# Attention plus mixture of experts: queries and keys channels-first in four 32-row strips, fp32 scores

## The chip, the cores and the metric

One NeuronCore of a Trainium2 chip runs the program. The metric is the device time of one execution in microseconds (us). Three executions of the kernel before took 228.99, 229.08 and 229.48 us, a median of 229.08. One more execution was recorded by the profiler; its span, from the first to the last instruction, is 227.5 us.

## What is computed

The input is 4 sequences of 256 tokens with 256 channels, normalised per token. Attention has 16 heads of 16 channels with rotary embedding and a causal mask; a mixture of 8 experts (the best 2 of 8, 176 hidden units each) and one shared expert is fed by the same normalised input; all is added to the input.

```python
q = (xn @ Wq + bq).reshape(B, S, H, D); k, v alike       # B 4, S 256, H 16, D 16
q, k = _apply_rope(q, cos, sin), _apply_rope(k, cos, sin)
scores = einsum('bshd,bthd->bhst', q, k) / sqrt(D)       # causal, then softmax
out = x + einsum('bhst,bthd->bshd', attn, v) @ Wo + bo + moe(xn)
```

## The kernel before

The program is written engine by engine, each engine's instructions in the order in which they stand, with semaphores between them. It has three stages.

**Projection** (lines 291 to 333, 391 to 468, 597 to 677 and 837 to 871). The 1024 tokens are taken in 8 tiles of 128. TensorE transposes a tile of normalised input (`x_turn`, L843) and multiplies it in fp32 with the weights of q, k, v and gate (`first_product`, L849: 512 and 264 columns); tokens lie on the 128 partitions of the result. VectorE adds the bias (L641), multiplies by the cosines (L650) and adds the half that GpSimd multiplied by the sines (L603). Each fp32 value of q and k is then split into three bf16 parts by ScalarE and GpSimd (`part0`, `rest`, `part1`, `part2`), VectorE lays the parts into 8 slots of 16 channels per head (`fill_slots`, L615 and L616), TensorE turns the 128 slot channels of every head onto the partitions (`stack`, L868), and VectorE and ScalarE copy the result out of PSUM (L620, L404). A score is then one bf16 matmul with 128 contracted rows. The loop over the tiles runs with a lag of three tiles.

**Attention** (lines 345 to 371, 471 to 518, 623 to 627, 744 to 799, 891 to 1000 and 1080 to 1101). A unit is one group of 4 heads of one sequence; there are 16. For each unit TensorE first computes queries by keys (`max_scores`, L902 for the mask, L906), VectorE reduces them to the maximum of each row (`row_max`, L626, three reductions of 512 elements), GpSimd splits the maxima into three bf16 parts, TensorE turns them (`top_turn`, L917) and ScalarE writes them into a spare slot of the stacked queries (`top_turned`, L422). Then TensorE computes keys by queries with the maximum subtracted inside the matmul (`scores`, L973), ScalarE takes the exponential (L478, 768 elements), GpSimd clears what the mask forbids (`select`, L350), and TensorE multiplies with v (`weighted`, L989, fp32). The four heads of a unit go to four different strips of 32 output partitions there. Once per sequence the products are copied out, turned back (`rows_back`, L999), divided by their sums (`attended`, L760 and L764) and turned again for the output projection (`att_turn`, L1012). Maxima run three units ahead of scores. The gate of the experts (about forty small VectorE instructions) and the weight norms are threaded between the units.

**Experts** (lines 801 to 833 and 1023 to 1122). 26 steps of `up`, `spread` and `down`; the first `up` stands ahead of the last attention work. This stage is not edited apart from its entry.

TensorE runs an fp32 matmul as two passes, and the trace records each pass as a matmul of its own: `weighted` issues 8 matmuls per unit and 16 are recorded.

Of the kernel before, what the change touches and what calls it, by code (L numbers as in the profile page):

```python
# [5 lines left out]
P = 128  # L6
TOKENS, DIM = 1024, 256
# [5 lines left out]
STRIP = 32  # L13
SLOTS = 8
TOPS = 6
STACK = SLOTS * HD
# [9 lines left out]
PARTS = 3  # L26
CWC = EXPERTS + 1
UNITS_A = BATCH * GROUPS
MAXES = 3
AHEAD = 3  # L30
# [4 lines left out]
SPARE = SEQ + P  # L35
SQW = 5
# [4 lines left out]
FIRST_ROWS = 2  # L41
NEG = -1e30
ATT_BANK = (4, 5, 4, 6)
LAG = 3

# [4 lines left out]
def moe_attention_block(nc, x, wqkvg, bqkv, wo, bo, gate_b, w13, w2, cosines, sines, ident, identb, causal,  # L50
                        tie, rows_of, out):
    with ExitStack() as ctx:  # L52
# [13 lines left out]
        q_st = sb("q_st", [P, HEADS, TOKENS], BF16)  # L66
        k_st = sb("k_st", [P, HEADS, TOKENS], BF16)
        v_pad = sb("v_pad", [P, TILES, HEADS, STRIP])
        att_t = v_pad[:, 0:TILES // 2].rearrange("p t h d -> p (t h d)").rearrange("p (k t) -> p k t", k=KT2)
        top = sb("top", [P, TILES, HEADS])  # L70
        top_r = sb("top_r", [P, TILES, HEADS])
        slots_more = sb("slots_more", [P, HEADS * STACK])
        att = sb("att", [P, TILES, DIM])

        top_p = att[:, :, 0:GROUPS * STRIP // 2].bitcast(BF16).rearrange("p t (g c) -> p t g c", g=GROUPS)
        w_qkvg = sb("w_qkvg", [P, KT2, QKVG])
        o_t = w_qkvg[:, :, :].rearrange("p k n -> p (k n)")[:, 0:GROUPS * SEQ].rearrange("p (g t) -> p g t", g=GROUPS)
# [3 lines left out]
        b_qkv = sb("b_qkv", [P, 3 * DIM])  # L81
# [3 lines left out]
        sin_s = sb("sin_s", [P, 2, 2, HD // 2])  # L85
# [9 lines left out]
        rsum = sb("rsum", [P, 2, HEADS])  # L95
# [12 lines left out]
        work = sb("work", [P, 2 * GROUPS * GH * 384])  # L108
        taken = [0]

        def carve(words):
            a = taken[0]
            taken[0] += words
            assert taken[0] <= 2 * GROUPS * GH * 384
            return work[:, a:a + words]

        xn = carve(3 * DIM).rearrange("p (r d) -> p r d", r=3)
        xt = carve(2 * KT2 * P).rearrange("p (r k t) -> p r k t", r=2, k=KT2)
        qk_s = carve(2 * 2 * DIM).rearrange("p (r d) -> p r d", r=2)
        rot1 = carve(2 * 2 * DIM).rearrange("p (r d) -> p r d", r=2)  # L120
        rot2 = carve(2 * 2 * DIM).rearrange("p (r d) -> p r d", r=2)
        qk_r = carve(2 * 2 * DIM).rearrange("p (r h d) -> p r h d", r=2, d=HD)
        qk_rest = carve(2 * 2 * DIM).rearrange("p (r h d) -> p r h d", r=2, d=HD)
        slots = [at.bitcast(BF16).rearrange("p (h n d) -> p h n d", h=2 * HEADS, n=SLOTS)
                 for at in (carve(HEADS * STACK), carve(HEADS * STACK), slots_more[:, :])]
        taken[0] = 0
        p_t = carve(2 * GROUPS * GH * 384).rearrange("p (r g i c) -> p r g i c", r=2, g=GROUPS, i=GH)
# [11 lines left out]
        qkv_in = sem("qkv_in")  # L139
        late_in = sem("late_in")  # L140
        experts_in = sem("experts_in")
        ones_set = sem("ones_set")
# [5 lines left out]
        centered = sem("centered")  # L148
# [13 lines left out]
        qk_ready = sem("qk_ready")  # L162
        vg_ready = sem("vg_ready")
        qk_done = sem("qk_done")
        v_done = sem("v_done")
        z_done = sem("z_done")
        rot1_done = sem("rot1_done")
        rot2_done = sem("rot2_done")
        roped = sem("roped")
        part0_done = sem("part0_done")  # L170
        rest_done = sem("rest_done")
        part1_done = sem("part1_done")
        part2_done = sem("part2_done")
        slots_done = sem("slots_done")
        st_ready = [sem(f"st_ready{n}") for n in range(2)]
        st_done = [sem(f"st_done{n}") for n in range(2)]
        top_steps = sem("top_steps")
        top_done = sem("top_done")
# [14 lines left out]
        ot_ready = sem("ot_ready")  # L193
        ot_done = sem("ot_done")
        o_ready = sem("o_ready")
        sums_done = sem("sums_done")
        att_done = sem("att_done")
        at_ready = sem("at_ready")
        at_done = sem("at_done")
        a_ready = sem("a_ready")  # L200
# [12 lines left out]
        def stack_bank(i, n):  # L213

            return 2 if n == 1 and i >= TILES - LAG else 6


        tail_max = {(5, 0): (0,), (5, 1): (1,), (6, 0): (2,), (6, 1): (3, 4), (7, 0): (5, 6), (7, 1): (7, 8)}

        def max_cut(n):  # L220

            u, r = divmod(n, MAXES)
            b, g = divmod(u, GROUPS)
            if r == 0:
                return b, 0, g * GH, GH, P, 4 + n % 2
            return b, 1, g * GH + 2 * (r - 1), 2, SEQ, 4 + n % 2

        def squares(j):

            words = 2 * KT2 * P // 2  # L230
            if j < 8:
                at = slots_more[:, j * words:(j + 1) * words]
            elif j < 11:
                at = b_qkv[:, (j - 8) * words:(j - 7) * words]
            else:
                at = w_qkvg[:, :, :].rearrange("p k n -> p (k n)")[:, GROUPS * SEQ + (j - 11) * words:GROUPS * SEQ + (j - 10) * words]
            return at.bitcast(BF16).rearrange("p (n k t) -> p n k t", n=2, k=KT2)

        def on_pool(j):

            return j < EARLY or (j - EARLY) % 2 == 0

# [10 lines left out]
        def _(sp):  # L253
# [5 lines left out]
            sp.dma_start(w_qkvg[:, :, :], wqkvg).then_inc(w_in, 16)  # L259
            sp.dma_start(id_b[:, :], identb).then_inc(late_in, 16)  # L260
            sp.dma_start(b_o[:, :], bo.partition_broadcast(P)).then_inc(late_in, 16)
            sp.dma_start(b_g[:, :], gate_b.partition_broadcast(P)).then_inc(late_in, 16)
            sp.dma_start(mask[:, :], causal).then_inc(late_in, 16)
            sp.dma_start(tie_s[:, :], tie.partition_broadcast(P)).then_inc(late_in, 16)
            sp.dma_start(w_o[:, :, :], wo.rearrange("(k p) n -> p k n", p=P)).then_inc(late_in, 16)
            sp.dma_start(w_13[:, :, :, :], w13).then_inc(experts_in, 16)
            sp.dma_start(w_2[:, :, :], w2).then_inc(experts_in, 16)
            sp.dma_start(pick[:, :], rows_of).then_inc(experts_in, 16)
            for n in range(TILES // 2):
# [5 lines left out]
        def _(pool):  # L275
# [4 lines left out]
            pool.memset(top_p[:, :, :, PARTS * GH:], 0.0).then_inc(pads_set, 1)  # L280

            for ring in slots:
                pool.memset(ring[:, :, TOPS, :], 0.0).then_inc(pads_set, 1)
            pool.wait_ge(pads_set, 6)
            for ring in slots:
                for i in range(GH):
                    pool.memset(ring[:, HEADS:, TOPS, :].rearrange("p (g i) d -> p i g d", i=GH)[:, i, :, PARTS * i:PARTS * (i + 1)],
                                -1.0).then_inc(pads_set, 1)
            pool.wait_ge(ln_set, 1)
            for i in range(FIRST_ROWS):  # L290
                pool.tensor_scalar(xn[:, i, :], xin[:, i, :], lnt[:, 1, i:i + 1], lnt[:, 0, i:i + 1],
                                   ALU.add, ALU.mult).then_inc(norm_done, 1)

            def rest(i):

                pool.wait_ge(part0_done, i + 1)
                if i >= 2:
                    pool.wait_ge(part2_done, i - 1)
                pool.tensor_tensor(qk_rest[:, i % 2], qk_r[:, i % 2], slots[i % 3][:, :, 0, :], ALU.subtract).then_inc(rest_done, 1)

            def part2(i):
                pool.wait_ge(part1_done, i + 1)
                pool.tensor_tensor(slots[i % 3][:, :, 2, :], qk_rest[:, i % 2], slots[i % 3][:, :, 1, :],
                                   ALU.subtract).then_inc(part2_done, 1)
# [864 lines left out]
```

## Time and profile before

| | us |
|---|---|
| median of three executions | 229.08 |
| span of the profiled execution | 227.5 |
| VectorE busy | 174.3 |
| TensorE busy | 193.7 |
| ScalarE busy | 122.2 |
| GpSimd busy | 115.9 |

The profiled execution's own time is its span and what lies around it; the median is 1.6 us above the span. Times of single instructions and of stretches come from that one execution, counted from the start of its span. The trace calls TensorE's matmuls PE and its weight loads PEld, VectorE DVE, ScalarE ACT, GpSimd POOL, and the DMA-issuing SyncE SP. The letter q behind an engine means its sequencer, so that SPq is an issued DMA. A merged row of the timeline gives the time from the start of its first instruction to the end of its last, and their number behind an x.

### The profile page before, as it was taken

How to read it: one execution, taken by the hardware profiler on the slowest of the kernel's cores; microseconds unless marked ns; L12 is line 12 of the kernel's file. 1: busy time of each engine (PE TensorE's matmuls, PEld its weight loads, DVE VectorE, ACT ScalarE, POOL GpSimd, SP SyncE). 2: the span in 40 equal slices, each digit the busy share in tenths (PEclk: the TensorE clock that was granted, in tenths of full speed). 3: DMA queues.
4: the chain of work that ended last, by engine and by line, in shares of the span. 5: the costliest groups of instructions: out<-in, count | busy, mean ns of one | idle time of the engine just before them, and what ended most of it. 6: DMA issues, size and time to landing. Idle time of an engine off the chain costs nothing. (4 is left out here: it accounts for less than half of the span.)

```text
span 227.5 us, 4213 instructions
## 1 busy us (share of the span) xinstructions
PE 193.7 (85%) x1532; PEld 120.5 (53%) x1532; DVE 174.3 (77%) x334; ACT 122.2 (54%) x201; POOL 115.9 (51%) x197
## 2 busy tenths in 40 slices
PE   8398397777396878979899888999999999999992
PEld 3145185444393656657676745565554457554460
DVE  0897999999999687997957977846666684666762
ACT  2047557554476796986868977713333330333330
POOL 8117775555766267666664484524333342433341
PEclk9979979999978899999999999999999999999998
DMA  4892000000000000000000000000000002000002
GB/s 157 292 399 95 1 0 3 1 0 4 0 3 0 0 0 3 4 0 3 0 3 3 1 0 3 1 1 3 0 0 0 3 0 92 0 0 3 0 1 92
DMA packets 4200, 6.67 MB, mean 29 GB/s; under 512 B 1081, under 2 KB 3641, under 8 KB 4052
## 3 DMA queue, kind: packets, MB, share of 16 engines
q1 hardware_dynamic: 3748, 5.98, 7.1%
q10 hardware_dynamic: 432, 0.43, 0.6%
q8 instruction: 12, 0.20, 0.4%
q14 instruction: 8, 0.07, 0.1%
HBM read 5.36 MB, written 1.05 MB: 28 GB/s over the span
## 5 line engine op out<-in xcount | busy, mean ns | idle before, releaser
L382 POOL TENSOR_TENSOR work<-work 128x512 f16<-128x512 f32 (+1 forms) x26 | 30.1, 1158 | 53.5 <-ACT work L526 53.5
L535 ACT ACTIVATE work<-ps 128x512 f32<-128x512 f32 (+1 forms) x26 | 15.5, 595 | 48.2 <-PE ps L1033 48.2
L1033 PE MATMUL ps<-xh,w 128*128 128x512 f16 (+1 forms) x104 | 39.5, 380 | 0.0
L1033 PE MATMUL ps<-xl,w 128*128 128x512 f16 (+1 forms) x104 | 39.4, 379 | 0.0
L626 DVE TENSOR_REDUCE top<-ps 128x2 f32<-128x512 f32 (+1 forms) x48 | 31.6, 686 | 8.6 <-PE ps L906 8.3
L816 DVE SCALAR_TENSOR_TENSOR work<-work,ps 128x512 f32<-128x512 f32 (+1 forms) x26 | 17.8, 686 | 20.3 <-ACT work L535 20.3
L478 ACT ACTIVATE work<-ps 128x768 f32<-128x768 f32 x32 | 25.9, 812 | 10.5 <-PE ps L973 10.2
L350 POOL TENSOR_SCALAR_AFFINE_SELECT work<-work 128x512 f32<-128x512 f32 x32 | 19.7, 640 | 17.5 <-ACT work L478 17.5
L1071 PE MATMUL ps<-w,work 128*128 128x256 bf16 (+1 forms) x208 | 27.0, 273 | 0.4 <-POOL work L382 0.4
L849 PE MATMUL ps<-w_qkvg,work 128*128 128x512 f32 (+1 forms) x64 | 25.9, 539 | 0.9 <-ACT work L414 0.9
L1071 PEld LDWEIGHTS ps<-w,work 128*128 128x128 f16 (+1 forms) x208 | 18.4, 97 | 7.8 <-issue 4.8
L868 PE MATMUL ps<-id_b,work 128*128 128x128 bf16 x192 | 14.1, 232 | 9.6 <-DVE work L616 5.0
L824 DVE SCALAR_TENSOR_TENSOR work<-work,bound,ps 128x512 f32<-128x512 f32 (+1 forms) x26 | 19.4, 747 | 2.6
L902 PE MATMUL ps<-mask,id_b 128*128 128x256 bf16 (+1 forms) x48 | 15.6, 324 | 5.1 <-DVE top L626 4.3
L868 PEld LDWEIGHTS ps<-id_b,work 128*128 128x128 bf16 x192 | 12.5, 105 | 14.0 <-DVE work L616 8.6
L830 DVE TENSOR_TENSOR work<-work,ps 128x512 f32<-128x512 f32 (+1 forms) x26 | 17.9, 688 | 2.4
L906 PE MATMUL ps<-k_st,q_st 128*128 128x128 bf16 (+1 forms) x128 | 18.4, 254 | 0.0
L314 POOL TENSOR_TENSOR work<-work,sin_s 128x256 f32<-128x256 f32 x16 | 15.4, 981 | 5.1 <-DVE work L641 5.1
L526 ACT ACTIVATE work<-work 128x512 f16<-128x512 f32 (+1 forms) x26 | 16.1, 621 | 3.2 <-DVE work L830 3.2
L422 ACT ACTIVATE q_st<-ps 16x1024 bf16<-16x1024 bf16 x16 | 16.3, 1017 | 0.4
L849 PEld LDWEIGHTS ps<-w_qkvg,work 128*128 128x128 f32 x64 | 12.3, 210 | 7.7 <-issue 7.0
L1033 PEld LDWEIGHTS ps<-xh,w 128*128 128x128 bf16 (+1 forms) x104 | 10.2, 98 | 10.9 <-issue 1.5
(146 smaller groups left out, 353.9 us busy)
## 6 DMA issues: line engine op xcount, KB each, us to landing
w<-in_w SPq DMA_DIRECT2D x1, 1584.0 KB
out<-att SPq DMA_DIRECT2D x4, 256.0 KB, 2.3
w<-in_w SPq DMA_DIRECT2D x1, 832.0 KB
w_qkvg<-in_wqkvg SPq DMA_DIRECT2D x1, 776.0 KB, 8.3
xin<-in_x SPq DMA_DIRECT2D x1, 768.0 KB, 6.9
b_qkv<-in_bqkv ACTq DMA_DIRECT2D x1, 384.0 KB, 4.3
xin<-in_x SPq DMA_DIRECT2D x1, 256.0 KB, 5.2
w_o<-in_wo SPq DMA_DIRECT2D x1, 256.0 KB, 7.7
```

What stands on the lines that cost most here:

```text
L350: pool.affine_select(out=w, in_=w, compare_op=ALU.is_ge, fill=0.0, base=0, pattern=[[0, GH], [1, P]], channel_multiplier=-1).then_inc(sel_ ...
L382: pool.tensor_tensor(hp[0:r, 1, v % 4, :], h32[0:r, v % 4, :], hp[0:r, 0, v % 4, :], ALU.subtract).then_inc(hl_done, 1)
L478: act.activation(p_t[:, b % 2, pair // 2, 2 * (pair % 2):2 * (pair % 2) + 2, :], ps[:, k0:k0 + 2, 0:384], ACT.Exp, scale=HD ** -0.5).then_ ...
L626: dve.tensor_reduce(top[:, 2 * b + s, h0:h0 + heads], ps[:, bank, :].rearrange("p (h t) -> p h t", t=keys), AX.X, ALU.max).then_inc(max_do ...
L816: dve.scalar_tensor_tensor(s1[0:r, v % 2, :], th[0:r, v % 2, :], 1.0, ps[0:r, k0, :], ALU.add, ALU.mult).then_inc(s1_done, 1)
L824: dve.scalar_tensor_tensor(s2[0:r, v % 2, :], s1[0:r, v % 2, :], bound[0:r, 2, v % JT:v % JT + 1], ps[0:r, k0 + 1, :], ALU.mult, ALU.mult) ...
L830: dve.tensor_tensor(h32[0:r, v % 4, :], s2[0:r, v % 2, :], ps[0:r, k0 + 2, :], ALU.mult).then_inc(h_done, 1)
L849: mm = pe.matmul(ps[:, bank + i % 2, 0:c1 - c0], xt[:, i % 2, k, :], w_qkvg[:, k, c0:c1], start=(k == 0), stop=(k == KT2 - 1))
L868: mm = pe.transpose(ps[0:STACK, stack_bank(i, n) + m, :].bitcast(BF16)[:, h * P:(h + 1) * P], slots[i % 3][:, n * HEADS + m * HEADS // 2 + ...
L906: mm = pe.matmul(bank[:, i, :], q_st[0:STACK, h0 + i, q0:q0 + P], k_st[0:STACK, h0 + i, b * SEQ:b * SEQ + keys], start=False, stop=True, s ...
L1033: mm = pe.matmul(ps[0:r, k0 + n, :], w_13[:, n, k, j * P:j * P + r], part[:, k, t0:t0 + HALF], start=(k == 0 and m == 0), stop=(k == KT2 - ...
L1071: mm = pe.matmul(y_bank(t), hp[0:r, n, v % 4, t * P:(t + 1) * P], w_2[0:r, j, :], start=False, stop=(j == JT - 1 and n == 1), skip_group_c ...
```

## The change

The stages Projection and Attention are rewritten; Experts stays.

In Projection the weights of q and k are first put into another column order on the chip, even channels and odd channels apart (`w_turned`), and the product is taken with the weights as the stationary operand, so that channels lie on partitions and 256 tokens of a whole sequence on the columns. The cosines and sines are turned once. VectorE multiplies straight out of PSUM (`turn`, four instructions of 256 elements for each of even and odd), GpSimd adds and subtracts (`rope`, two instructions of 512 elements per sequence). The result goes to a scratch tensor in DRAM (`away`, two DMAs of 256 KB per sequence) and comes back with head i of each group in partitions 32i to 32i+15 (`strips`, four DMAs of 128 KB). Bf16 parts, slots, stacking and their copies are gone.

In Attention every score is an fp32 matmul of 32 contracted rows in the strip of its head. Row 16 of a strip holds the maxima (queries) and -1 (keys), the rest is zero. The maxima of a unit are turned by one matmul, copied by ScalarE and put into row 16 by two small DMAs (`top_away`). Maxima run four units ahead; in one half of a unit the maxima of two strips are issued beside the scores of the other two. Products are turned back and divided unit by unit. SyncE's queue has the maxima of five units ahead of the last sequence's strips.

```diff
-AHEAD = 3
+AHEAD = 4
...
+            def away(b):
+                for e in range(2):
+                    sp.wait_ge(roped, 2 * b + e + 1)
+                    sp.dma_start(scratch[b].rearrange("m (e p) t -> p e m t", e=2)[:, e],
+                                 turned[b % 2][:, :, e, :]).then_inc(turned_out[e], 16)
+            def strips(b):
+                for e in range(2):
+                    sp.wait_ge(turned_out[e], 16 * (b + 1))
+                for i in range(GH):
+                    sp.dma_start(qk[STRIP * i:STRIP * i + HD, :, b, :, :].rearrange("p m g t -> p m (g t)"),
+                                 scratch[b].rearrange("m (d i g) t -> i d m (g t)", g=GROUPS, i=GH)[i]).then_inc(stack_in[b], 16)
+            def top_away(u):
...
+                sp.wait_ge(topt_done, u + 1)
+                for s in range(2):
+                    sp.dma_start(qk[HD:P:STRIP, 0, b, g, s * P:(s + 1) * P],
+                                 top_c[s * GH:(s + 1) * GH, u % TOPS, :]).then_inc(tops_in[u % TOPS], 16)
+            away(0)
...
+            for b in range(BATCH):
+                if b == BATCH - 1:
+                    for u in range(ROWS_FIRST):
+                        top_away(u)
+                strips(b)
+                if b + 1 < BATCH:
+                    away(b + 1)
+            for u in range(ROWS_FIRST, UNITS_A):
+                top_away(u)
...
+            def zeros(b):
+                for m in range(2):
+                    act.activation(qk[:, m, b, :, :], ones[:, 0:1].unsqueeze(2).to_broadcast([P, GROUPS, SEQ]),
+                                   ACT.Copy, scale=0.0).then_inc(zeros_set, 1)
...
+                for m in range(2):
+                    raw = ps[:, 2 + 2 * (b % 2) + e, m * SEQ:(m + 1) * SEQ]
+                    bias = b_qk[:, 2 * m + e:2 * m + e + 1]
+                    dve.scalar_tensor_tensor(with_cos[b % 2][:, m, e, :], raw, bias, cos_t[:, :], ALU.add, ALU.mult)
+                    last = dve.scalar_tensor_tensor(with_sin[b % 2][:, m, e, :], raw, bias, sin_t[:, :], ALU.add, ALU.mult)
...
+            def row_max(u, half):
...
+                dve.tensor_reduce(top[:, u, 0, h], ps[:, 2 * half:2 * half + 2, 0:P], AX.X, ALU.max)
+                dve.tensor_reduce(top[:, u, 1, h], ps[:, 2 * half:2 * half + 2, P:SPARE], AX.X, ALU.max).then_inc(max_done, 1)
...
+            def maxes(u, half, s):
...
+                for i in (2 * half, 2 * half + 1):
+                    r = slice(STRIP * i, STRIP * (i + 1))
+                    mm = pe.matmul(ps[:, i, s * P:s * P + (s + 1) * P], qk[r, 0, b, g, s * P:(s + 1) * P],
+                                   qk[r, 1, b, g, 0:(s + 1) * P], start=False, stop=True, skip_group_check=True)
...
+            def scores(u, half, s):
...
+                for i in (2 - 2 * half, 3 - 2 * half):
+                    r = slice(STRIP * i, STRIP * (i + 1))
+                    mm = pe.matmul(ps[:, 4 + i, s * SEQ:s * SEQ + (2 - s) * P], qk[r, 1, b, g, s * P:(s + 1) * P],
+                                   qk[r, 0, b, g, s * P:], start=(s == 0), stop=True, skip_group_check=True)
...
+            for u in range(AHEAD):
+                for half in range(2):
+                    max_free(u, half)
+                    masks(half)
+                    maxes(u, half, 0)
+                    maxes(u, half, 1)
+                if 2 <= u < 4:
+                    top_turn(u - 2)
...
             for u in range(UNITS_A):
...
+                n = u + AHEAD
+                if n < UNITS_A and n % GROUPS == 0:
+                    pe.wait_ge(stack_in[n // GROUPS], 16 * GH)
+                pe.wait_ge(tops_in[u % TOPS], 16 * 2 * (u // TOPS + 1))
+                if n < UNITS_A:
+                    max_free(n, 0)
+                if u >= BACK:
+                    if u > BACK:
+                        pe.wait_ge(att_done, u - BACK)
+                    rows_back(u - BACK, lambda s: ps[:, s, SPARE:])
+                if u >= 1:
+                    pe.wait_ge(exp_done, 2 * u - 1)
+                if n < UNITS_A:
+                    masks(0)
+                if u + 2 < UNITS_A:
+                    top_turn(u + 2)
...
+                for s in range(2):
+                    if n < UNITS_A:
+                        maxes(n, 0, s)
+                    scores(u, 0, s)
+                if n <= UNITS_A:
+                    max_free(n, 1)
...
+                if u >= 1:
+                    pe.wait_ge(exp_done, 2 * u)
+                if u >= 2:
+                    if u >= 3:
+                        pe.wait_ge(o_out_done, u - 2)
+                    weighted(u - 2, lambda i, t: ps[STRIP * i:STRIP * (i + 1), 4 + t, SPARE:])
+                if n < UNITS_A:
+                    masks(1)
+                for s in range(2):
+                    if n < UNITS_A:
+                        maxes(n, 1, s)
+                    scores(u, 1, s)
```

ScalarE's list per unit is then: exponential of half 0, `top_turned` for two units ahead, exponential of half 1, and the copy of the products of two units before (`o_out`). VectorE's is: row maxima of half 0, `attended` for four units before, row maxima of half 1, then what the gate has.

## Rows read from the trace of the kernel before

**Rows 1.** Page, part 2: busy tenths in 40 slices, and the granted clock

```profile
DVE  0897999999999687997957977846666684666762
...
PEclk9979979999978899999999999999999999999998
```

**Rows 2.** Windows by stage: stretch, length, then busy time by engine, clock, DMA

```profile
11.60:78.70 67.10, 49.92 (x377) 34.53 (x377) 63.18 (x121) 39.98 (x74) 39.97 (x48) 0.90 0.11 43
78.70:133.00 54.30, 47.39 (x624) 34.47 (x622) 45.13 (x100) 43.99 (x58) 33.76 (x90) 1.00 0.01 2
133.00:140.80 7.80, 7.21 (x58) 3.86 (x57) 4.84 (x11) 6.43 (x13) 6.18 (x10) 1.00 0.01 2
140.80:227.50 86.70, 82.16 (x457) 44.94 (x456) 56.13 (x81) 30.03 (x56) 30.10 (x26) 0.99 0.04 13
```

**Rows 3.** Groups by form, 11.6 to 78.7 us: busy us, mean ns | idle before

```profile
L404 ACT ACTIVATE q_st<-ps 128x1024 bf16<-128x1024 bf16 x8 | 8.2, 1022 | 0.7 <-PE ps L868 0.7
...
L299 POOL TENSOR_TENSOR work<-work 128x512 f32<-128x512 f32 x6 | 6.9, 1157 | 12.0 <-ACT work L395 12.0
...
L641 DVE TENSOR_TENSOR work<-ps,b_qkv 128x512 f32<-128x512 f32 x8 | 5.4, 681 | 0.0
...
L593 DVE SCALAR_TENSOR_TENSOR xl<-ps,xh 128x256 f16<-128x256 f32 x8 | 3.3, 408 | 0.0
...
L435 ACT ACTIVATE work<-work,lnt 128x256 f32<-128x256 f32 x6 | 3.0, 508 | 0.2
```

**Rows 4.** Timeline, start of the program: start us, us, engine, line, instruction

```profile
1.26 0.46 ACTq L388 DMA_DIRECT2D cos_s<-in_cosines  x1
...
9.98 1.10 POOL L291 TENSOR_SCALAR work<-xin,lnt 128x256 f32<-128x256 f32 x2 [4.56 <-DVE lnt L589]
...
11.66 6.03 PE L849 MATMUL ps<-w_qkvg,work 128*128 128x512 f32 x12
```

**Rows 5.** Timeline of TensorE around one change of its tiling

```profile
86.21 0.38 PE L906 MATMUL ps<-k_st,q_st 128*128 128x256 bf16 x2
86.52 1.51 PE L989 MATMUL ps<-work,v_pad 128*32 128x256 f32 x32
87.87 0.28 PE L917 MATMUL ps<-id_b,att 128*32 128x128 bf16 x2
```

**Rows 6.** Timeline, end of attention and entry to the experts

```profile
131.85 0.86 PE L989 MATMUL ps<-work,v_pad 128*32 128x256 f32 x16 [0.79 <-POOL work L350]
...
133.13 0.38 PE L1033 MATMUL ps<-xh,w 128*128 128x512 f16 x1
...
137.48 1.04 PE L999 MATMUL ps<-id_f,w_qkvg 128*128 128x128 f32 x8
...
145.08 3.72 PE L1058 MATMUL ps<-w_o,v_pad 128*128 128x256 f32 x16
```

**Rows 7.** Groups by form, 78.7 to 133 us

```profile
L478 ACT ACTIVATE work<-ps 128x768 f32<-128x768 f32 x32 | 25.9, 812 | 10.5 <-PE ps L973 10.2
...
L626 DVE TENSOR_REDUCE top<-ps 128x2 f32<-128x512 f32 x26 | 17.8, 686 | 0.0
...
L764 DVE TENSOR_TENSOR att<-ps,rsum 128x256 f32<-128x256 f32 x6 | 2.3, 420 | 0.0
...
L569 DVE SCALAR_TENSOR_TENSOR gt<-gt 128x64 f32<-128x64 f32 x3 | 1.4, 471 | 0.1
...
L760 DVE RECIPROCAL rsum<-ps 128x16 f32<-128x16 f32 x6 | 1.1, 226 | 0.3 <-PE ps L999 0.2
```

**Rows 8.** Waits in 78.7 to 133 us: who waited for whom, us, times, longest

```profile
ACT work L478 <- PE ps L973: 10.2, 10, 2.5
DVE top L626 <- PE ps L906: 8.0, 6, 2.2
```

**Rows 9.** DMA issues: KB each, median us from issue to landing

```profile
out<-att SPq DMA_DIRECT2D x4, 256.0 KB, 2.3
...
cos_s<-in_cosines ACTq DMA_DIRECT2D x1, 16.0 KB, 4.5
```

More of the change, by code:

```diff
@@ L13 @@
 STRIP = 32
-SLOTS = 8
-TOPS = 6
-STACK = SLOTS * HD
+FREQS = HD // 2
+PARTS = 3
+BACK = 4
 EXPERTS, INTER = 8, 176
@@ L289, in _ @@
-            pool.wait_ge(ln_set, 1)
[L290 to L299, printed above, removed]
@@ new lines, in _, with select @@
+            pool.wait_ge(ln_set, 2)
+            norm(1)
+            for b in range(BATCH):
+                if b + 2 < BATCH:
+                    norm(b + 2)
+                rope(b)
+            def select(u, half):
+                pool.wait_ge(exp_done, 2 * u + half + 1)
+                i = 2 * (1 - half)
+                w = p_t[:, u % RING, i:i + 2, :].rearrange("p i (n t) -> p (i n) t", n=2)[:, :, 0:P]
+                pool.affine_select(out=w, in_=w, compare_op=ALU.is_ge, fill=0.0, base=0,
+                                   pattern=[[0, 4], [1, P]], channel_multiplier=-1).then_inc(sel_done, 1)
@@ L680, in _ @@
+            for half in range(2):
+                row_max(0, half)
+            dve.wait_ge(e_done, 1)
+            dve.tensor_scalar(gt[:, 2], gt[:, 1], 1.0, None, ALU.add).then_inc(u_done, 1)
+            for u in range(1, AHEAD):
+                for half in range(2):
+                    row_max(u, half)
             score, biased, best, first, second = gt[:, 11], gt[:, 12], gt[:, 13], gt[:, 14], gt[:, 15]
@@ L784, in _ @@
                     gate_score()
-                b = u // GROUPS - 1
-                if b >= 0 and u % GROUPS == 0:
-                    products(b)
-                if b >= 0 and u % GROUPS == 1:
-                    attended(b)
                 if u == 12:
@@ L978, in weighted @@
-            def weighted(u):
+            pe.wait_ge(tables_wide, 2)
+            for s in range(2):
+                for n in range(2):
+                    mm = pe.transpose(ps[:, 4, n * SEQ + s * P:n * SEQ + (s + 1) * P], tables[:, n, s, :], id_f[:, :])
+            mm.then_inc(tables_ready, 1)
+            warm(2)
+            x_turn(0)
+            warm(8)
+            for b in range(BATCH):
+                queries_keys(b)
+                if b == 0:
+                    pe.wait_ge(wvg_in, 16)
+                if b + 1 < BATCH:
+                    x_turn(b + 1)
+                values_gate(b)
```

828 lines of the change are left out of this document (345 added, 483 removed).

## The prediction, made before the result was known

> **What bounds the kernel now.** I read the page's slices first, for the stretches in which one engine is full [rows 1]. VectorE stands at nine tenths or more from 12 to about 70 us and falls off afterwards. Then I cut the span at the points where the work changes and read the windows [rows 2]. In Projection (11.6 to 78.7) VectorE works 63.18 of 67.1 us, TensorE 49.92: this stage is VectorE's, 67 / 8 = 8.4 us per tile. In Attention (78.7 to 133.0) TensorE works 47.39, VectorE 45.13 and ScalarE 43.99 of 54.3 us: none is full. The waits show a ring: ScalarE waits for scores, VectorE for the products that it reduces [rows 8]. That is 54.3 / 16 = 3.4 us per unit. From the first `up` at 133.13 [rows 6] TensorE is nearly full (82.16 of 86.70 in the last window, rows of the experts alone) and the change leaves it so. The tail from that `up` to the end is 227.5 - 133.1 = 94.4 us.
>
> So the question is what Projection costs without the slots, and whether fp32 scores in strips keep a unit near 3.4 us.
>
> **The price of an fp32 pass.** 16 recorded passes of 256 columns take 3.72 us [rows 6]; without the last one's own 0.38, 3.34 / 15 = 0.22 us a pass, 0.11 for 128 columns, two passes per matmul. A plain fp32 transpose has one pass; 8 take 1.04 us, 0.13 each [rows 6].
>
> **Start.** The normalised first 256 tokens are ready at 9.98 + 1.10 = 11.1 us [rows 4]. Four transposes give 11.7. ScalarE copies 512 elements instead of 256, about 0.6 us (between 0.51 for 256 and 1.02 for 1024 [rows 3]), then its second copy 0.6, then two weight re-orderings of 256 elements at 0.51 [rows 3]: 13.9. Its eight zero fills at 1.02 [rows 3] lie before that or behind it (four, to 18.0), beside TensorE's first product, whose next input is wanted at about 20; if they ran 2 us late, 2 us would be added. First q/k product at 14.0, against 11.66 before [rows 4].
>
> **Projection.** Per sequence TensorE has 8 matmuls of 256 columns (16 x 0.22 = 3.5), 4 of 264 for v and gate (8 x 0.22 = 1.8) and 4 transposes (0.5): 5.8 us. VectorE has 8 instructions of 256 elements out of PSUM at 0.41, values 0.68, a small copy under 0.2 and the low part of x at 0.75 (an estimate from 0.41 for half of it) [rows 3]: 4.9. GpSimd has two of 512 at 1.16 and two normalisations at 0.55 [rows 3, 4]: 3.4. TensorE bounds: 4 x 5.8 - 0.5 (no transposes in the last) = 22.7, to 36.7. VectorE's last copies end at 38.0, and there the maxima start. The granted clock averaged 0.90 in this stage before [rows 2], with two dips [rows 1]; one dip of a slice now would cost about 3 us.
>
> **The way by DRAM.** `away` has the shape of the output DMA, 256 KB, 2.3 us from issue to landing [rows 9]; issuing costs about 0.46 us each [rows 4]. Sequence 0 is rotated at about 21.5, away at 24, back through four DMAs at about 28.5, ten microseconds before its first use. What hides it is TensorE's work on sequences 1 to 3; without that cover it would cost 7 us. Sequences 1 and 2 land before 40. Sequence 3 stands on SyncE behind five units' maxima, the last of which come from the third iteration (about 57); it lands near 62 and is wanted at unit 8, near 77. `top_away(5)` queues behind it for 2 us of issuing and still has some 3 us.
>
> **Ahead of the loop.** Four units' maxima: per half two masks (0.22), a change of tiling, the strips, then VectorE's two reductions. 512 elements take 0.69 [rows 7], 256 I put at 0.41: 1.1 per half. TensorE's half is 0.22 + 0.1 + 0.1 + 0.65 = 1.1. Both work in step: 8 x 1.15 + the first fill 1.1 = 10.2, to 48.2. The first maxima leave for row 16 at 46.1 and need 0.46 for issue, 0.2 for the second and 2.3: the loop starts at 49.2.
>
> **The strips.** No row of before runs matmuls in four row strips. The nearest is `weighted`, whose heads go to four column strips: one unit more (32 recorded against 16) costs 1.51 - 0.86 = 0.65 us [rows 5, 6]. One after the other its passes would be 8 x 0.22 + 8 x 0.11 = 2.64. So four strips run fully at once there. A half of a unit in the new loop has the same columns per strip (128 + 256, two passes): 0.65 if row strips do as column strips do, 2.64 if they take turns. I take 0.65, because that row is the nearest one, and keep 2.64 for the range. A change of tiling: the tiling after `weighted` starts 1.35 us after the first of 32 passes that last 1.30, and the 32 start 0.31 us after two bf16 matmuls of 256 columns, which stream for about 0.22 [rows 5]. That is 0.05 and 0.09; I take 0.1, with 0.1 more for the first fp32 load, and bound it by nothing and 0.31.
>
> The column strips of this trace overlap four-fold (2.64 / 0.65 = 4.1). Against that speaks a figure of the Trainium skill, on the page TensorE: Matmul & The Clock Gate, section Measured speedup vs the span model: four row tiles there gave 3.07 times, which would be 2.64 / 3.07 = 0.86 us for a half. Rival 2 is such a case.
>
> **One iteration.** TensorE: rows back 0.27, masks 0.22, maxima turned 0.3, half 0 0.85, products 0.75, masks 0.32, half 1 0.85: 3.55 us. A ring of the same length binds from the fifth unit on: rows back to half 0 (1.65), its end at VectorE (0.2), reductions 1.1, then `attended` (reciprocal 0.23, 128 elements from PSUM 0.29 by half of 0.42 and a fixed part [rows 7], a step between: 0.55), which the next rows back waits for: 3.5. ScalarE has 2 x 0.81 [rows 7], 0.27 and 0.37: 2.3, hidden. The maxima's way (half 0 end 1.85, exponential 0.81, copy 0.27, two issues, 2.3) takes 5.7 us of two iterations, 7.1: hidden by 1.4. The wait for it stands at the head of an iteration, so all of TensorE's iteration queues behind it, and the other three engines wait for that. GpSimd keeps two selections per unit and loses the four small splitting steps: hidden. The gate's instructions are unmoved relative to the units and stand on VectorE ahead of the next maxima; a Newton step (0.47 and its two neighbours, 1.1 [rows 7]) lengthens three iterations by about 0.6, and what the other gate work costs falls into units 1 to 3 and 12 to 14, where products or maxima are lacking.
> The sum: units 0 to 3 take 2.8, 3.0, 3.3, 3.5; 4 to 11 take 3.6 each and 1.6 for the Newton steps; 12 to 15 take 2.9 each (no maxima): 12.6 + 30.4 + 11.6 = 54.6. The weight norms (three times 0.7) and four pairs of transposes (0.3) add 3.3. 57.9, to 107.1. From the last scores to the first `up` 2.0, as before by the two transposes and products that stand between: 109.1.
>
> **The sum.** 109.1 + 94.4 = 203.5 of span, 1.6 around it: **205.1 us**. Against the span of before: the first `up` comes 24 us earlier, 29.5 (78.7 - 49.2) from Projection and the first maxima, 5.5 lost in Attention.
>
> **Rivals.** (1) *The strips take turns*, on TensorE in the loop: slower. Each of 24 half units with maxima and scores takes 2.64 for 0.65 (+47.8) and each of 16 with maxima or scores alone 1.3 for 0.65 (+10.4): 263 us. If only their weight loads take turns, at no less than the 0.11 a pass of 128 columns has [rows 6], 16 loads make 1.76: +26.6 and +3.7, 235 us. It decides from 24 us / (24 + a third of 16 halves) = 0.8 us more per full half, that is 1.45 instead of 0.65. For it: no row strip is on record, and each fp32 matmul needs two loads of 128 columns here where `weighted` needs 32. Against it: those four strips overlap fully. Section LDWEIGHTS (loading the stationary operand) of the same page of the Trainium skill speaks for the loads: their time goes by the columns, not by the contracted rows. Chance 0.14. (2) *The strips overlap, but loads show*: the second 128 columns of weights of each strip can be loaded only when the first are done with, so that one load of 0.11 per pass shows, two per half: 0.87 for 0.65 in 40 halves, +8.8: 214 us. Against it: the eight transposes hide theirs (0.13 a piece for 0.11 of streaming) [rows 6]. Chance 0.14. (3) *The maxima's DMAs become the wait*: small DMAs at 4.5 us, as the 16 KB in the start [rows 9], make two iterations 7.9 us, 3.95 each for 3.6: +6, 211 us. Against it: those 4.5 were measured while the program's inputs were loading, and 2.3 with nothing else under way; by then the queues are empty. Chance 0.12.
>
> **How the numbers follow.** The forecast has 0.60, from 197 (iterations of 3.1) to 215 (4.2 by late waits). Rivals 2 and 3 lie inside. The range leaves out rival 1 and a little at each end: 193 to 225. Faster by over 0.2% (about what a measurement of this kernel can tell from no change): all but rival 1 and a rest, 0.86; slower 0.13; same 0.01.
>
> **What would show it.** The first q/k product at 14 and the first exponential near 51 us in the timeline: Projection. Four row strips starting within some ns of each other and half a unit's strips in 0.65 to 0.85 us: the strips. Exponentials 7.2 us apart per two units between units 5 and 11: the iteration. TensorE waiting for row 16's DMA would show rival 3, and an unbroken chain of loads rival 1. A granted clock of 0.5 (1.2 GHz) in the loop, where it was 1.00, would prove me wrong in another way.

## The result, and the profile after

Four executions of the changed kernel took 214.56 to 216.72 us, a median of 215.09, beside a median of 229.28 for the kernel before on the same chip: a ratio of 0.940, with an interval of 0.936 to 0.943. That is 14.2 us less, where the prediction's sum gives 24. The recorded execution is the longest of the four, 216.72 us with a span of 215.0. Where single executions of one kernel differ below, the mean granted clock stands beside the time, because it is what differs.

The page of the changed kernel, part 2, against [rows 1]:

```profile
span 215.0 us, 4463 instructions
...
DVE  2946888754386987786776178167676692677652
PEclk9978999855599999999999979999999999999997
```

VectorE's full stretch is gone. In its place stand three slices (43 to 59 us) in which TensorE was granted about half its clock. From the first masks on the granted clock is 1.00 up to 41.2 us, 0.50 from there to 58.2 and 1.00 again in the loop. The windows by stage, against [rows 2] (stretch, length, busy time and count of PE, PEld, DVE, ACT and POOL, granted clock, DMA share, GB/s):

```profile
13.90:39.20 25.30, 24.18 (x109) 20.62 (x110) 18.39 (x44) 6.96 (x10) 10.99 (x12) 0.93 0.58 136
39.20:56.60 17.40, 17.40 (x88) 8.00 (x88) 9.37 (x19) 3.81 (x7) 5.56 (x7) 0.56 0.44 91
...
58.40:117.70 59.30, 57.88 (x957) 40.70 (x955) 45.48 (x129) 33.88 (x64) 24.99 (x38) 1.00 0.07 12
117.70:215.00 97.30, 90.92 (x520) 49.00 (x516) 59.03 (x89) 36.27 (x69) 35.56 (x35) 0.97 0.04 12
```

The second row is the stretch that the prediction calls "ahead of the loop": the maxima of four units, 17.4 us at a mean clock of 0.56. TensorE counts as busy in all of it. The timeline of TensorE and VectorE in that stretch (start us, us, engine, line, instruction, idle time before it in brackets):

```profile
39.16 0.38 PE L847 MATMUL ps<-mask,id_b 128*128 128x256 bf16 x2 [1.09 <-DVE z L588]
...
41.77 0.61 PE L847 MATMUL ps<-mask,id_b 128*128 128x256 bf16 x2
42.31 1.65 PE L860 MATMUL ps<-qk 32*128 32x128 f32 x8
43.90 0.61 PE L847 MATMUL ps<-mask,id_b 128*128 128x256 bf16 x2
...
46.13 0.42 DVE L595 TENSOR_REDUCE top<-ps 128x2 f32<-128x256 f32 x1 [1.10 <-PE ps L860]
```

A half of a unit takes 43.90 - 41.77 = 2.1 us, and VectorE, which needs 1.1 for its two reductions, waits 1.10 us in the half shown and at least as long in each one behind it. TensorE had also waited 1.09 us just before the first masks, for VectorE's last copy.

In the loop the strips do what was forecast. Four strips start within a few ns of each other, and from the first pass of a half to the next work on the full array is 90.87 - 90.00 = 0.87 us:

```profile
90.00 0.38 PE L860 MATMUL ps<-qk 32*128 32x128 f32 x2
90.01 0.49 PE L870 MATMUL ps<-qk 32*128 32x256 f32 x2
...
90.87 0.44 PE L938 MATMUL ps<-id_f,o_c 128*128 128x128 f32 x2
```

### The profile page after: what moved, and what is told of

It reads as the page before. It is cut to its first block, busy times and chain, and to the rows that moved or that the text cites. A ratio compares the mean times of both kernels' runs of the same rounds, so it can differ in the third digit from the quotient of the medians.

```text
span 215.0 us, 4463 instructions
## 1 busy us (share of the span) xinstructions
PE 202.6 (94%) x1722; PEld 124.2 (58%) x1722; DVE 141.0 (66%) x324; ACT 88.7 (41%) x161; POOL 83.4 (39%) x104
## 4 chain that ended last, share of the span: by engine, by line
PE 50%; issue 24%; POOL 12%; ACT 6%; DVE 3%; ACTq 2%; POOLq 1%; DVEq 0%
POOL work L395 12%; PE ps L860 12%; PE ps L813 7%; PE ps L931 6%; PE ps L870 6%; PE ps L847 5%; PE ps L823 3%; PE ps L965 3%; PE ps L881 2%; PE ps L938 2%; ACT qk L412 2%; ACT w L515 2%; ACTq L404 2%; PE ps L944 1%; PE ps L840 1%
## 5 line engine op out<-in xcount | busy, mean ns | idle before, releaser
L366 POOL TENSOR_SCALAR_AFFINE_SELECT p_t<-p_t 128x512 f32<-128x512 f32 x32 | 20.5, 642 | 47.9 <-ACT p_t L464 47.8
L464 ACT ACTIVATE p_t<-ps 128x768 f32<-128x768 f32 x32 | 25.9, 810 | 27.5 <-PE ps L870 27.2
L860 PE MATMUL ps<-qk 32*128 32x128 f32 (+1 forms) x256 | 34.9, 398 | 0.0
L870 PE MATMUL ps<-qk 32*128 32x256 f32 (+1 forms) x256 | 30.2, 354 | 0.0
L595 DVE TENSOR_REDUCE top<-ps 128x2 f32<-128x256 f32 x32 | 13.6, 425 | 19.3 <-PE ps L860 18.9
L860 PEld LDWEIGHTS ps<-qk 32*128 32x128 f32 x256 | 19.6, 214 | 8.2 <-issue 8.2
L870 PEld LDWEIGHTS ps<-qk 32*128 32x128 f32 x256 | 22.4, 188 | 2.6 <-issue 1.6
L596 DVE TENSOR_REDUCE top<-ps 128x2 f32<-128x512 f32 x32 | 21.8, 681 | 0.0
L813 PE MATMUL ps<-work,att 128*128 128x256 f32 x64 | 16.2, 411 | 2.4 <-issue 2.4
L813 PEld LDWEIGHTS ps<-work,att 128*128 128x128 f32 x64 | 13.3, 210 | 5.0 <-issue 2.9
L965 PEld LDWEIGHTS ps<-xl,w 128*128 128x128 bf16 (+1 forms) x104 | 10.4, 100 | 9.9 <-issue 0.8
```

The lines of the kernel that those rows point to most:

```text
L366: pool.affine_select(out=w, in_=w, compare_op=ALU.is_ge, fill=0.0, base=0, pattern=[[0, 4], [1, P]], channel_multiplier=-1).then_inc(sel_d ...
L464: act.activation(p_t[:, u % RING, i:i + 2, 0:SPARE], ps[:, 4 + i:6 + i, 0:SPARE], ACT.Exp, scale=HD ** -0.5).then_inc(exp_done, 1)
L596: dve.tensor_reduce(top[:, u, 1, h], ps[:, 2 * half:2 * half + 2, P:SPARE], AX.X, ALU.max).then_inc(max_done, 1)
L813: mm = pe.matmul(ps[:, 2 + 2 * (b % 2) + e, m * SEQ:(m + 1) * SEQ], w_turned[:, k, m, e, :], xt[b % 2][:, k, :], start=(k == 0), stop=(k = ...
L860: mm = pe.matmul(ps[:, i, s * P:s * P + (s + 1) * P], qk[r, 0, b, g, s * P:(s + 1) * P], qk[r, 1, b, g, 0:(s + 1) * P], start=False, stop= ...
L870: mm = pe.matmul(ps[:, 4 + i, s * SEQ:s * SEQ + (2 - s) * P], qk[r, 1, b, g, s * P:(s + 1) * P], qk[r, 0, b, g, s * P:], start=(s == 0), s ...
```

## The experiments

The first theory was that the clock, and nothing else, separates 215 from 205. It left open what brings the clock down: the idle gap ahead of the maxima (theory G), or maxima that keep only two of four row strips at work (theory H).

**Fill the gap.**

```diff
+            pe.wait_ge(xl_done, BATCH)
+            warm(6, 0)
             pe.wait_ge(even_done, BATCH)
             pe.wait_ge(odd_done, BATCH)
-            pe.wait_ge(xl_done, BATCH)
```

> Six dense bf16 matmuls of 512 columns (bank 0, nobody reads them) fill TensorE's wait from 37.9 to 39.2 us, between its last v/gate product and the first masks. Theory G (that idle gap is why the granted clock falls to 0.5 at 41.2 us): the clock stays at 1.0 through the maxima ahead of the loop, the eight halves take 1.18 us each instead of 2.1, the first exponential comes near 51 instead of 58.4, and the time falls by 6 to 7 us to about 208.5. Theory H (it is the maxima themselves, two of four row strips at work, that bring the clock down): the clock falls all the same, later by no more than the 1.3 us that are filled, and the time is 215 within 1.

Measured: 206.89 us for the 208.5 of theory G, ratio 0.901 (0.896 to 0.906); mean clocks 0.976 to 0.999 in all four executions, against 0.937 to 0.950. Windows of this kernel for the maxima, the loop and the tail, then the timeline around the gap:

```profile
38.90:49.80 10.90, 10.82 (x89) 5.53 (x88) 8.58 (x19) 3.81 (x7) 5.58 (x7) 1.00 0.71 144
...
50.90:110.20 59.30, 57.88 (x957) 40.70 (x956) 45.47 (x129) 33.89 (x64) 25.02 (x38) 1.00 0.07 12
110.20:205.90 95.70, 89.26 (x520) 48.67 (x516) 58.90 (x89) 36.15 (x69) 35.55 (x35) 0.98 0.04 12
```

```profile
37.62 1.46 PE L888 MATMUL ps<-ones 128*128 128x512 bf16 x6
38.92 0.38 PE L847 MATMUL ps<-mask,id_b 128*128 128x256 bf16 x2
...
41.28 0.39 PE L847 MATMUL ps<-mask,id_b 128*128 128x256 bf16 x2
41.60 0.92 PE L860 MATMUL ps<-qk 32*128 32x128 f32 x8
42.46 0.39 PE L847 MATMUL ps<-mask,id_b 128*128 128x256 bf16 x2
```

A half takes 42.46 - 41.28 = 1.18 us, and the first exponential comes at 50.91 instead of 58.43. These 7.5 us are nearly all of the 8.2 between the medians; the loop has the same length in both, 59.3. So the clock costs what was missing, and filling the gap is enough to keep it.

**Thicken the maxima instead**, the gap left as it is: dense matmuls behind each half, or all 128 rows contracted.

```diff
                     maxes(u, half, 1)
+                    warm(2)
```

> Two dense bf16 matmuls of 512 columns (0.43 us at full clock, bank 7, nobody reads them) behind each of the eight halves of maxima ahead of the loop: TensorE gets more to do in just the stretch that is too long. Theory H (sparse maxima bring the clock down): clock 1.0 from 41 us on, a half takes 1.18 + 0.43 = 1.6 us, the eight end at 39.2 + 12.9 = 52.1 instead of 56.6, and the time falls by 4 to 5 us to about 210.5, although work was added. Theory G (the gap before them does it): the clock is at 0.5 from 41.2 to 58 all the same, each pair costs 0.86 us, 8 x 0.86 = 6.9 us more: 222. A mixture (the clock comes back after one short dip) would give about 212.

```diff
-                    r = slice(STRIP * i, STRIP * (i + 1))
+                    r = slice(0, P) if u < AHEAD else slice(STRIP * i, STRIP * (i + 1))
```

> The maxima of the four units ahead of the loop contract over all 128 rows instead of one head's 32, so that each matmul fills the array and two of them take turns; their maxima are those of four heads summed and no longer the reference's. At full clock a half's matmuls then take 2 x (128 + 256) columns in two passes, 16 x 128 columns less 4 of them, about 1.3 us instead of 0.65, so a half 1.18 + 0.65 = 1.85. Theory H (few rows at work bring the clock down): clock 1.0, eight halves 14.8 us, to 54.0 instead of 56.6: 2 to 3 us faster than the change, about 212.5, with twice the passes one after the other. Theory G, or a clock that wants something else than rows at work: at 0.5 a half takes 3.4 to 3.7 us, the eight end at about 67, 226.

Measured: 210.51 us (0.911 to 0.922) and 210.71 (0.915 to 0.922), with mean clocks of 0.976 to 0.999 and 0.990 to 0.991: both over 4 us faster than the change, with more work in the slow place. The halves of the second, at full clock:

```profile
40.75 0.38 PE L847 MATMUL ps<-mask,id_b 128*128 128x256 bf16 x2
40.97 1.48 PE L860 MATMUL ps<-qk 128*128 128x128 f32 x8
42.28 0.38 PE L847 MATMUL ps<-mask,id_b 128*128 128x256 bf16 x2
```

A half is 1.53 us (1.85 had been expected: without a change of tiling the masks follow at once). These two came out as theory H says, and the filled gap as theory G says. With the gap filled the sparse maxima keep the clock, so they are not the cause alone; that the gap isn't either is what these eight executions suggest. The last experiment weakens it, because there the sparse maxima mostly kept the clock with the gap open.

**Order of the passes in the loop**: all maxima of a half ahead of all its scores, in both halves.

```diff
                 for s in range(2):
                     if n < UNITS_A:
                         maxes(n, 0, s)
+                for s in range(2):
                     scores(u, 0, s)
```

> In the loop the maxima's passes of a half unit (row strips 0 and 1, or 2 and 3) are all issued ahead of the scores' passes (the other two strips), instead of alternating with them: no work is added or taken away, but two strips are at work at a time instead of four. Theory C (the four strips run at once, as they start 7 ns apart): each of the 24 halves that have both takes 0.65 us more, 15.6 in all, less up to 0.4 us per iteration that TensorE now waits: 227 to 231. Rival T (strips take turns on the array, and what is short is the pass itself): the order doesn't matter, 215 within 1. With two strips at work the clock may fall in the loop as it did ahead of it: then 240 or more.

Measured: 209.79 us (0.909 to 0.919), faster than the change. Both expectations missed, for two reasons. The first is in the loop, which takes 58.0 us from the first exponential to the last, as against 57.8:

```profile
85.38 0.38 PE L860 MATMUL ps<-qk 32*128 32x128 f32 x2
85.41 0.48 PE L870 MATMUL ps<-qk 32*128 32x256 f32 x2
85.59 0.49 PE L860 MATMUL ps<-qk 32*128 32x128 f32 x4
85.73 0.38 PE L870 MATMUL ps<-qk 32*128 32x256 f32 x2
85.92 0.38 PE L860 MATMUL ps<-qk 32*128 32x256 f32 x2
...
86.26 0.33 PE L944 MATMUL ps<-id_f,att 128*128 128x128 f32 x1
```

The scores (L870) start at 85.41, though every pass of the maxima (L860), the last two of which start from 85.92 on, stands ahead of them in the program. A strip takes its own passes as soon as it is free; the order among strips doesn't matter, and the four are at work together as before. So this run could not separate theory C from rival T. The second reason is the clock, which by its mean stayed up ahead of the loop in three of four executions (0.977 and 0.984 twice; 0.938 and 216.48 us in the fourth), although nothing was changed there.

**Four strips or two.** The scores read the strips of the maxima, so that two strips carry all passes (on top of the filled gap). The scores are then those of other heads, so the output is not the attention's; the instructions are the same.

```diff
-                    r = slice(STRIP * i, STRIP * (i + 1))
+                    r = slice(STRIP * (i ^ 2), STRIP * ((i ^ 2) + 1))
```

> On top of the filled gap (the six dense matmuls of e1_gap, 206.9 us): the scores of the loop read the same two row strips as the maxima issued with them instead of the other two, so that two strips carry all eight passes and two stay empty. The scores are then those of other heads, and the output is not the reference's; instructions, columns and bytes are the same. Theory C (four strips run at once, each strip passing its own queue): the 24 halves that have both take 1.5 instead of 0.86 us, 15.6 us in all, less what TensorE waits for VectorE in the middle units (1.6 in all), so 220 to 222; more if the clock falls. Rival T (the strips take turns and a pass is simply short): no change, 207.

Measured: 222.69 us, 15.8 above the run that it is built on, and the loop 71.1 us for 57.8. A half:

```profile
86.57 0.49 PE L860 MATMUL ps<-qk 32*128 32x128 f32 x4
86.89 0.60 PE L870 MATMUL ps<-qk 32*128 32x256 f32 x4
87.33 0.60 PE L860 MATMUL ps<-qk 32*128 32x256 f32 x4
87.76 0.39 PE L870 MATMUL ps<-qk 32*128 32x128 f32 x4
88.08 0.44 PE L939 MATMUL ps<-id_f,o_c 128*128 128x128 f32 x2
```

88.08 - 86.57 = 1.51 us for 0.87. Theory C stands: four strips run fully at once. The time is 0.7 above the 220 to 222 that were expected; the recorded execution has a stretch at half clock in the tail, from 133.5 us on, which the expectation had not counted. In its loop (51.5 to 122.7 us) the granted clock was 1.00 throughout, though only two strips were at work there: two strips alone did not bring it down.

**The last q and k loads ahead of the maxima on SyncE's queue** (on top of the filled gap).

```diff
-ROWS_FIRST = 5
+ROWS_FIRST = 0
```

> On top of the filled gap (206.9 us): SyncE issues the last q and k loads (of sequence 3) before any unit's maxima, as it would without that part of the change. Theory Q (the queue): these loads wait for the last store, issued at 43.4 to 44.4 us and landing 4.9 us later, and their own issue takes 1.7, so the first maxima leave at about 50.5 instead of 46.7; the loop, which started without a wait for them at 49.8, starts 3.5 to 3.8 us later: 210 to 211, and up to 3 more if the idle TensorE brings the clock down. Rival N (the maxima have so much room that the order doesn't matter): 207.

Measured: 216.47 us (0.935 to 0.946), 9.6 more where 3.5 to 6.8 had been expected. SyncE's issues, then TensorE's first masks of the loop:

```profile
44.60 0.94 SPq L277 DMA_DIRECT2D scratch<-work  x2
51.06 1.72 SPq L285 DMA_DIRECT2D qk<-scratch  x4
52.82 9.49 SPq L293 DMA_DIRECT2D qk<-top_c  x6
```

```profile
57.43 0.58 PE L847 MATMUL ps<-mask,id_b 128*128 128x256 bf16 x2 [7.77 <-DMA qk<-top_c]
```

The loads follow the store only at 51.06, where 50.5 - 1.7 = 48.8 had been reckoned, and the first maxima, issued at 52.82, land only at 57.4, 4.6 us later and behind the loads' data. With the maxima first (issued at 46.72) they were there by 49.15, and TensorE didn't wait for them at all. In the recorded execution the clock was at half when the loop began; the one execution at 0.983 took 213.5 us, so some 6.6 us are the queue and the rest is the clock.

**The change once more.**

> The change itself once more, on the same chip as the others, five rounds. If the fall of the clock ahead of the loop belongs to the kernel, all runs are at 214.5 to 217 with a mean clock near 0.94; if it depends on where the chip's steps of the clock happen to fall against the program, some runs have 0.98 and lie at 207 to 209 (the run of the paired order, whose maxima ahead of the loop are the same, had 0.98 three times of four).

Measured: 216.27 us, six executions from 214.92 to 216.57, mean clocks 0.937 to 0.950. With the four before it, the fall shows in ten of ten executions of this kernel. The chip matters for what may be compared. This run, the run with two strips, the one with the loads first and the next one shared a chip, so the change (a fall in 6 of 6) and kernels with the gap filled (in 0 of 10, the loads-first run left out) stand beside each other on it. The four experiments ahead of the run with two strips ran on a second chip and the last two of this section on a third, and the change is not known to have run on either. For the denser maxima and for the two kernels with the gap open that mostly kept the clock, the chip is therefore a rival that wasn't tested.

**Two more places where TensorE waits**, on top of the filled gap; `scale_down` holds four of the scalings of w_2.

```diff
-            warm(8)
+            warm(18)
...
+            scale_down(0)
             o_out(UNITS_A - 1, ps[:, 5, 0:SEQ].rearrange("p (s t) -> p s t", s=2))
...
-                if v < 4:
-                    for j in range(JT)[4 * v:4 * v + 4]:
-                        act.activation(w_2[:, j, :], w_2[:, j, :], ACT.Copy, scale=bound[:, 3, j:j + 1]).then_inc(w2_scaled, 1)
+                if v in (0, 2, 3):
+                    scale_down(v or 1)
```

> On top of the filled gap (206.9 us), two more places. The eight dense matmuls that stand ahead of the first q and k product become 18: TensorE's wait of 2.4 us there is filled, and the half clock from 15 to 18.4 us, which lengthens that product from 3.6 to 5.4, should go: -1.7. The four scalings of w_2 that stand on ScalarE ahead of the transposed gate weights' copy are done between the last two units' outputs, where ScalarE waited 2.5 us: the copy starts at once, -0.8, and the first `spread` with it. Together 204 to 204.5. If the start is bounded by VectorE all the same, only the second shows: 206.

Measured: 205.40 us, ratio 0.897 (0.895 to 0.900), an interval below those of all kernels above but the filled gap's. The first q and k product, of the change and of this kernel:

```profile
13.93 5.34 PE L813 MATMUL ps<-work,att 128*128 128x256 f32 x16 [2.41 <-issue]
```

```profile
13.95 3.69 PE L817 MATMUL ps<-work,att 128*128 128x256 f32 x16 [0.56 <-issue]
...
116.51 0.60 PE L980 MATMUL ps<-cw_t,pick 27*128 27x512 bf16 x2 [0.31 <-ACT cw_t L523]
```

The product is back at 3.69 us, and the wait ahead of the first `spread` falls from 1.1 to 0.31; the tail is 94.9 us. Expected were 204 to 204.5; the first exponential moved by 1.35 us (50.91 to 49.56) instead of 1.7.

**Squares off GpSimd**, and **the gap opened again**, both on top of the last kernel.

```diff
-            return j < EARLY or (j - EARLY) % 2 == 0
+            return j < EARLY
```

> On top of e8_best (205.4 us): the five squares of weights that GpSimd takes in the loop go to ScalarE, which waits for scores in every iteration. In the loop VectorE's small steps of the gate took 0.54 and 0.98 instead of 0.22 us where such a square (1.04 us on GpSimd) lay beside them. Theory S (the two engines hinder each other there): all Newton steps take 0.22 to 0.24, TensorE's two waits for `attended` (1.6 us in all) shrink to under 0.5, and the time falls by about 1 us to 204.3. Rival R (the long steps have another cause): the steps stay long, 205.4, or up to 0.5 more by ScalarE's 0.63 per square in the ring.

```diff
-            warm(6, 0)
```

> e8_best (205.4 us) without the six dense matmuls of the gap ahead of the maxima. If it takes the gap and the maxima behind it to bring the clock down, the granted clock falls again ahead of the loop: 7 to 8 us more, about 213. If the dense start has changed that, it stays: 205.4.

The first measured 204.97 us (0.893 to 0.898) for 204.3, an interval that overlaps the last one's. The same Newton step with GpSimd's square beside it, and without:

```profile
74.77 1.04 POOL L372 TENSOR_TENSOR sq_more_room<-w 128x512 bf16<-128x512 bf16 x1
...
74.92 0.98 DVE L546 SCALAR_TENSOR_TENSOR gt<-gt 128x64 f32<-128x64 f32 x1
```

```profile
75.22 0.22 DVE L546 SCALAR_TENSOR_TENSOR gt<-gt 128x64 f32<-128x64 f32 x1
```

The loop shrinks by 57.8 - 57.0 = 0.8 us. Theory S is right for this step and too wide for others: a step of 0.63 us beside one of GpSimd's selections stayed, and TensorE's two waits for `attended` fell from 1.6 to 0.8 us, not under 0.5.

The second measured 205.80 us (0.897 to 0.899): five of six executions kept the clock (0.992 to 0.997), and the sixth took 212.24 at 0.958. So the open gap doesn't always bring the clock down. A fall of 17 us lowers the mean clock of an execution by 17 x 0.5 / 215 = 0.04. Counted by that mean, because one execution of each run is recorded (a much shorter stretch at half clock would not show in it), and over all runs whose maxima are those of the change, the fall is there in 12 of 20 executions with the gap open (10 of 10, 1 of 4, 1 of 6), and in none of 20 with it filled, the run with the loads first left out. So the filled gap protects; that denser maxima do so by themselves (0 of 8) isn't settled, beside relatives with the gap open that fell in 2 of 10. Why the change fell each time and its two relatives seldom stays open too.

In the traces the clock's steps come at other places of the program from one execution to the next: the first fall is at 13.86 us in the change, at 13.39 in its repeat and at 14.83 in the run with the reordered passes. In the run with dense matmuls behind each half it is at 13.59, between the two of the change, and there the clock is 1.00 from 17.1 to 50 us with the gap of 1.09 us still open. So in that execution the place of the steps is unlikely to be what kept the clock, which speaks for the denser maxima; for the reordered passes it may be. That the steps move would agree with the Trainium skill, page TensorE: Matmul & The Clock Gate, section What's actually happening, by which the gate watches TensorE on a time base that runs free of the kernel; no run here sets that time base, so it isn't shown.

## Why the prediction was right or wrong

The marks of the sum, in us of the span, beside the recorded executions of the change and of the filled gap:

| | predicted | change | gap filled |
|---|---|---|---|
| first q/k product | 14.0 | 13.93 | 13.61 |
| VectorE's last copies end | 38.0 | 38.9 | 38.6 |
| loop starts (its first masks) | 49.2 | 55.55 | 49.15 |
| last scores end | 107.1 | 116.2 | 108.6 |
| first `up` | 109.1 | 117.7 | 110.2 |
| end of the span | 203.5 | 215.0 | 205.9 |

**Ahead of the loop: the step that failed.** "8 x 1.15 + the first fill 1.1 = 10.2, to 48.2" took the full clock for granted. From the first masks to the loop the change takes 55.55 - 39.16 = 16.4 us; with the clock kept it is 49.15 - 38.92 = 10.2, and a half takes 1.18. (The quoted sum is 10.3. It ends with the last reduction; the loop was put 1.0 behind it, 49.2 - 38.0 = 11.2 in all, for a wait for row 16 that didn't come.) The prediction named a granted clock of 0.5 in the loop as what would prove it wrong. The clock fell ahead of the loop instead, and a fall of this length had no chance of its own anywhere in the forecast, although the prediction had TensorE waiting for VectorE's last copies in front of a stretch in which half of the strips stay empty. This was a rival, and its price follows from the prediction's own terms: eight halves of 2 x 1.1 instead of 1.15 us, 8.4 more. The fall costs 16.4 - 10.2 = 6.2 us here and 1.1 in the loop's first iteration, still at half clock (2.9 us from its first masks to the first exponential for 1.8): 7.3 of the 11.5 by which the span passes the sum. The other 4.2 are 1.2 for the later first masks, 1.6 for the rest of the loop and 2.9 for the tail, less the 1.0 just named and 0.5 between the last scores and the first `up`.

The measured 215.09 us lies inside the stated range, and 1.1 us from the 214 of rival 2, but that is luck: no weight load showed, the iterations took 3.9 us and not the 4.2 of the forecast's upper end, and the cause was the clock, for which no part of the range had been set aside.

**Projection: right within 1 us.** TensorE bounds it, at 5.67 us a sequence (5.8). The dip of a slice, which the prediction priced at 3 us and left out of the sum, came, and cost 5.34 - 3.69 = 1.65.

**The way by DRAM: hidden, but its DMAs were mis-sized.** The page, part 6, against [rows 9]:

```profile
scratch<-work SPq DMA_DIRECT2D x8, 256.0 KB, 4.9
qk<-scratch SPq DMA_DIRECT2D x16, 128.0 KB, 4.3
...
out<-att SPq DMA_DIRECT2D x4, 256.0 KB, 2.4
```

The 2.3 us had been taken from an output beside which no other large transfer ran. What makes the stores longer isn't shown: even the first two, issued from 22.42 to 24.01 us ahead of every load, kept the first load back until 27.50. Sequence 0 was then in place at about 33.5 instead of 28.5 (an estimate, the last of its loads issued by 29.24 and the 4.3 of these lines). The cover held to 39.2, so it cost nothing. The order on SyncE, of which the prediction says only what queues behind it, is worth 9.6 us, some 6.6 of them by the queue itself.

**The strips: right.** 0.87 us per half is the 0.85 of the iteration's sum (0.65, a change of tiling, the first load). Rival 1 would have had 2.64 us, or 1.76 if only the loads took turns, in place of the 0.65; it falls by the 0.87 and by the run with two strips, where twice the passes per strip add 0.64 (1.51 us a half). Rival 2 would have had 0.22 us more per half. The Trainium skill, page TensorEngine Tiling (Array Packing), section Key Properties, says that different tiles can load and multiply in parallel; the traces agree (0.87 against 1.51).

**The loop: 59.5 us with the clock kept (49.15 to 108.6) for 57.9.** By the starts of ScalarE's exponentials the first three iterations take 2.7, 2.7 and 3.5 us (2.8, 3.0, 3.3). Units 4 to 11, less the 0.7 for the weight norms and 0.3 for a pair of transposes that the prediction lists apart, take 3.5 to 4.8, a mean of 3.9 (3.6, and 0.2 for the Newton steps); four of them take 3.75 to 3.82. So an iteration is 0.1 to 0.2 us longer than put: first masks 0.31 for 0.22, products 0.79 for 0.75, a half 0.87 for 0.85.

**Rival 3: not seen** in the change, where TensorE waits for no maxima. With the loads first TensorE waits for them once, 7.8 us ahead of the loop; that is the order on the queue and not the rival's longer way in every iteration.

**The tail: 97.3 us for 94.4**, and 95.7 where no half clock falls into its entry (in the change it is 0.50 from 126.5 to 129.9 us). The gate weights' copy stood behind eight scalings on ScalarE; moving four of them brought the tail to 94.9.

## What to carry to other kernels

Cost the clock like an engine: where a change leaves TensorE idle and then gives it thin work, price that stretch at half clock as a rival of its own; a handful of dense matmuls in a wait that is there anyway may be worth more than they cost (here 8 us). Independent row strips give their full factor (1.51 us a half on two strips, 0.87 on four), and their order of issue may be chosen for the sake of what waits on them. On an in-order DMA queue, small transfers that release a loop belong ahead of large ones that have time.

## What was unexpected in the hardware

- Busy time doesn't tell the clock: TensorE counts as 17.40 of 17.40 us busy where the granted clock was 0.56, and the same work then took 2.1 instead of 1.18 us a half.
- Matmuls of different row strips overtake each other: scores began at 85.41 us, ahead of maxima passes (85.92) that were issued before them. The Trainium skill, page TensorE: Matmul & The Clock Gate, section Step-by-step: what each phase is for, says that matmuls stay in program order; for strips that don't share rows the measurement says otherwise.
- A VectorE step that reads two SBUF tensors of 64 elements took 0.98 us beside a GpSimd multiplication of 1.04 and 0.22 without it. The Trainium skill, GPSIMD Engine Reference, section Specifications, gives the reason: the two share their way to SBUF when VectorE reads two tensors from there. The trace agrees.
- Small DMAs behind large ones: row 16's came to be seen only 4.6 us after their issue behind 512 KB of loads, and were there within 2.4 us (46.72 to 49.15) with no loads ahead.
